# A perceiver block's tail reordered: which attention sums, numerators and output products TensorE runs around the last pair and the norms

**Profile.** One profiled execution on the slowest core, in us unless ns is written; L12 is line 12 of the kernel. 1 busy time (PEld: TensorE's weight loads), 2 busy tenths in 40 slices (PEclk: granted clock), 3 DMA queues, 4 the chain that ended last, 5 costly groups with the idle time before them and its releaser, 6 DMA issues.

```text
span 716.9 us, 18045 instructions
## 1 busy us (share of the span) xinstructions
PE 701.6 (98%) x7503; PEld 530.2 (74%) x7503; DVE 554.2 (77%) x904; ACT 478.2 (67%) x731; POOL 311.6 (43%) x117
## 2 busy tenths in 40 slices
PE   8999999999999999999999999999998999999998
PEld 3687888888888888888888888887876656654443
DVE  7767877878787887878787877889888888875552
ACT  5548778877887788788788878988857743111120
POOL 2007635755754575368337645744323426200000
PEclk9999999999999999999999999999999999999999
DMA  8533474345337344733543473356442103103301
GB/s 321 180 72 93 88 227 100 96 121 168 71 82 227 87 97 90 224 71 76 166 127 81 89 231 92 77 145 181 129 129 70 65 16 118 60 4 114 118 0 59
DMA packets 41183, 81.78 MB, mean 114 GB/s; under 512 B 21616, under 2 KB 21744, under 8 KB 39440
## 3 DMA queue, kind: packets, MB, share of 16 engines
q1 hardware_dynamic: 41104, 80.66, 40.8%
HBM read 38.38 MB, written 1.05 MB: 55 GB/s over the span
## 4 chain that ended last, share of the span: by engine, by line
PE 86%; DVE 7%; DMA 2%; ACT 2%; issue 1%; SPq 1%; POOL 0%; POOLq 0%
PE banks L331 69%; PE banks L1116 6%; PE banks L1145 6%; DMA ctx_raw<-in_ctxt 1%; DVE tile_mx L1431 1%; PE banks L1124 1%; DVE probs L1443 1%; PE banks L1129 1%; PE banks L547 1%; PE banks L467 1%; PE banks L530 1%; DVE kv_mem L1424 1%; ACT probs L1305 0%; SPq L365 0%; DVE q_all L710 0%
## 5 line engine op out<-in xcount | busy, mean ns | idle before, releaser
L1053 POOL TENSOR_TENSOR pp<-probs,pp 124x1664 f16<-124x1664 f32 x63 | 210.9, 3348 | 268.0 <-ACT pp L1301 268.0
L331 PE MATMUL banks<-wkv_hi,ctx_hi 128*124 128x256 f16 (+1 forms) x624 | 171.8, 275 | 0.0
L331 PE MATMUL banks<-wkv_hi,ctx_lo 128*124 128x256 f16 (+1 forms) x624 | 170.1, 273 | 0.0
L331 PE MATMUL banks<-wkv_lo,ctx_hi 128*124 128x256 f16 (+1 forms) x624 | 170.1, 273 | 0.0
L1431 DVE TENSOR_REDUCE tile_mx<-banks 124x128 f32<-124x1664 f32 x64 | 121.0, 1890 | 45.7 <-PE banks L1116 45.7
L331 PE MATMUL banks<-ctx_hi,wkv_hi 128*128 128x403 f16 x384 | 128.6, 335 | 1.0 <-DVE q_all L1523 1.0
L331 PE MATMUL banks<-ctx_hi,wkv_lo 128*128 128x403 f16 x384 | 128.4, 334 | 0.0
L331 PE MATMUL banks<-ctx_lo,wkv_hi 128*128 128x403 f16 x384 | 128.3, 334 | 0.0
L1443 DVE TENSOR_TENSOR probs<-banks,mx_row 124x1664 f32<-124x1664 f32 x63 | 118.3, 1878 | 2.2 <-ACT mx_row L1292 1.6
L1305 ACT ACTIVATE probs<-probs 124x1664 f32<-124x1664 f32 x63 | 100.2, 1591 | 18.8 <-DVE probs L1443 18.6
L1301 ACT CAST pp<-probs 124x1664 f16<-124x1664 f32 x63 | 99.4, 1577 | 0.0
(11 more groups left out here) (179 smaller groups left out, 1043.1 us busy)
## 6 DMA issues: line engine op xcount, KB each, us to landing
ctx_raw<-in_ctxt SPq DMA_DIRECT2D x24, 806.0 KB, 6.6
kv_mem<-kst SPq DMA_DIRECT2D x192, 100.8 KB, 2.2
kv_mem<-zt_hi SPq DMA_DIRECT2D x128, 100.8 KB, 2.2
ctx_raw<-in_we SPq DMA_DIRECT2D x8, 1024.0 KB, 4.9
kv_mem<-zt_lo SPq DMA_DIRECT2D x64, 100.8 KB, 2.2
q<-q_all SPq DMA_DIRECT2D x96, 16.0 KB, 1.9
xs<-in_x SPq DMA_DIRECT2D x4, 256.0 KB, 4.3
kv_mem<-in_wq SPq DMA_DIRECT2D x4, 256.0 KB, 6.0
```

The lines of the kernel that those rows point to most:

```text
L331: mm = nc.tensor.matmul(dst, (lh, ll)[a], (rh, rl)[b], start=first and i == 0, stop=last and i == n - 1)
L1053: nc.gpsimd.tensor_tensor(p_lo, pair_of(n), p_hi, ALU.subtract).then_inc(p_lo_ok, 1)
```

**Old kernel.**

- time, median of 3 runs: 718.84 (718.7 to 719.03)
- the profiled execution's own time: 719.14
- its span in the profile: 716.9
- PE busy: 701.6, 98% of the span
- DVE busy: 554.2, 77%
- ACT busy: 478.2, 67%
- POOL busy: 311.6, 43%
- granted TensorE clock: full in all 40 slices

**Reference program.**

```python
x = x + _L0_xattn_ref(_layernorm(x), ctx_768, ...)   # 16 heads, 1601 context tokens
x = x + _L0_attn_ref(_layernorm(x), ...)             # linear attention, below
x = x + _L0_ffn_ref(_layernorm(x), ...)              # 8 experts, top 2

# x: (8, 64, 512); linear attention with 16 heads of 32
Q = elu(x @ Wq.T + bq) + 1;  K = elu(x @ Wk.T + bk) + 1;  V = x @ Wv.T + bv
KV = einsum('bshd,bshe->bhde', K, V);  K_sum = K.sum(axis=1)
Z = 1.0 / (einsum('bshd,bhd->bsh', Q, K_sum) + 1e-06)
out = einsum('bshd,bhde,bsh->bshe', Q, KV, Z) @ Wo.T + bo
```

**Change tried.** Which work is done stays the same, but for the filler matmuls, of which 3 are left of 10. What changes is order, banks and waits:

- TensorE: `kv` of batch elements 0, 1 and 2 comes before the turning of the last pair's output rows, that of 3 right after it; the numerators of batch elements 0 to 3 (tiles 0 and 1) come around the turning of the normed rows of tiles 2 and 3. Tiles 0 and 1 are turned ahead of the values' products. The output product of tile 0 comes ahead of `kv(4)`, the others after the last numerators. `kv` has 4 pairs of banks in place of 2, and no longer waits for each `block_diagonal` in turn.
- VectorE: `block_diagonal(0)` and `(1)` come before the low parts of the last pair's turned output, `(2)` and `(3)` before the norms; `attention_rows(1)` moves ahead of the keys; the addition of tile 0's output product comes before `attention_rows(2)`.
- ScalarE: one exponential (`feature_exp(3)`) comes after the high parts of the last pair's turned output instead of before.
- POOL: the low part of the output product's weight comes before the norms, as soon as two feature maps are there; the bias is added after all eight feature maps.

```diff
+        KV_AT = (0, 2, 4, 0, 4, 6, 0, 4)
+        NUM_AT = (0, 4, 6, 0)
+        WO_AT = (2, 3, 0, 1)
...
+            pool.wait_ge(phi_ok, 2)
+            scaled_lo(pool, SPLIT)
             for n in (TT + 2, TT + 3):
                 norm_rstd(pool, n)
             pool.wait_ge(xn_ok, 2 * TT)
-            scaled_lo(pool, SPLIT)
             scaled_lo(pool, SPLIT + 1)
+            pool.wait_ge(phi_ok, 8)
             for t in range(TT):
                 add_bias(pool, bo2_row, t)
             scaled_lo(pool, SPLIT + 2)
@@ -524,86 +529,94 @@
-                if b >= 2:
-                    pe.wait_ge(bd_ok, b - 1)
                 for c in range(KD):
-                    mm = nc.tensor.matmul(banks[:, ODD + 2 * (b % 2) + c // 2, (c % 2) * (P + 1):(c % 2 + 1) * (P + 1)],
+                    mm = nc.tensor.matmul(banks[:, KV_AT[b] + c // 2, (c % 2) * (P + 1):(c % 2 + 1) * (P + 1)],
                                           phi_k[r:r + 64, t, c * P:(c + 1) * P], v_aug[t][r:r + 64, c, :], start=True, stop=True)
                 mm.then_inc(kv_full, 1)
-            def numerators(t):
...
+            def numerator(b):
...
+                if b % 2:
+                    mm.then_inc(f_full, 1)
             assert n_final % RING == 0
-            spin(banks[:, 0, :], 4)
+            kv(0)
+            kv(1)
             pe.wait_ge(ring_free, N0_LAST + n_final - 2)
-            kv(0)
-            spin(banks[:, 0, :], 6)
+            kv(2)
+            pe.wait_ge(ring_free, N0_LAST + n_final - 1)
+            spin(banks[:, ODD + 2, :], 3)
             pe.wait_ge(ring_free, N0_LAST + n_final)
             pe.wait_ge(o_ok, B * NP)
             for i in range(2):
-                ot_transposes(1, i, banks[:, i, :]).then_inc(ot_full, 1)
-            kv(1)
+                ot_transposes(1, i, banks[:, ODD + 2 + i, :]).then_inc(ot_full, 1)
+            pe.wait_ge(bd_ok, 1)
+            kv(3)
+            pe.wait_ge(bd_ok, 2)
             for i in range(2):
                 pe.wait_ge(ot_ok, i + 1)
                 mm = ot_by_wo(2, banks[:, 2, :], i)
             mm.then_inc(wo_full, 1)
             ot_by_wo(3, banks[:, 3, :]).then_inc(wo_full, 1)
-            kv(2)
-            kv(3)
+            pe.wait_ge(phi_ok, 4)
+            pe.wait_ge(bd_ok, 4)
+            for b in range(3):
+                numerator(b)
             for t in (2, 3):
                 pe.wait_ge(xn_ok, TT + t + 1)
-                rows_to_zt(t, banks[:, t, :]).then_inc(zt_full, 1)
-            numerators(0)
+                rows_to_zt(t, banks[:, ODD + t, :]).then_inc(zt_full, 1)
+            numerator(3)
             for t in (2, 3):
                 pe.wait_ge(zt_ok, t - 1)
                 zt_by(w_slots[1], t, banks[:, t, :]).then_inc(k_full, 1)
-            pe.wait_ge(bd_ok, 4)
+            pe.wait_ge(a_ok, 2)
             for i in range(2):
                 queries(1, i, banks[:, ODD + i, :]).then_inc(q_full, 1)
-            pe.wait_ge(a_ok, 1)
+            for t in range(2):
+                rows_to_zt(t, banks[:, ODD + 2 + t, :]).then_inc(zt_full, 1)
             for t in (2, 3):
                 zt_by(w_slots[2], t, banks[:, t - 2, :]).then_inc(v_full, 1)
+            def output(t):
+                pe.wait_ge(zt_ok, 2 + t + 1)
+                zt_by(w_slots[4], t, banks[:, WO_AT[t], :]).then_inc(wo_full, 1)
+            pe.wait_ge(lo2_ok, 5)
+            pe.wait_ge(lin_ok, 2)
+            output(0)
             pe.wait_ge(lin_ok, 4)
             kv(4)
+            pe.wait_ge(zt_ok, 4)
             kv(5)
-            numerators(1)
             kv(6)
+            pe.wait_ge(bd_ok, 5)
             kv(7)
-            numerators(2)
-            pe.wait_ge(bd_ok, B)
-            for t in range(2):
-                rows_to_zt(t, banks[:, ODD + t, :]).then_inc(zt_full, 1)
-            numerators(3)
-            pe.wait_ge(lo2_ok, 5)
+            pe.wait_ge(phi_ok, 8)
+            pe.wait_ge(bd_ok, 6)
+            numerator(4)
+            numerator(5)
+            pe.wait_ge(bd_ok, 8)
+            numerator(6)
+            numerator(7)
+            pe.wait_ge(a_ok, 3)
+            rows_to_zt(2, banks[:, ODD + 2, :]).then_inc(zt_full, 1)
+            output(1)
+            pe.wait_ge(a_ok, 4)
+            rows_to_zt(3, banks[:, ODD + 3, :]).then_inc(zt_full, 1)
+            output(2)
             def normed(t):
                 pe.wait_ge(xn_ok, 2 * TT + t + 1)
                 rows_to_zt(t, banks[:, ODD + t, :]).then_inc(zt_full, 1)
-            for t in range(TT):
-                if t < 2:
-                    pe.wait_ge(a_ok, 3 + t)
-                    rows_to_zt(2 + t, banks[:, ODD + 2 + t, :]).then_inc(zt_full, 1)
-                pe.wait_ge(zt_ok, 2 + t + 1)
-                zt_by(w_slots[4], t, banks[:, t, :]).then_inc(wo_full, 1)
-                if t == 2:
-                    normed(0)
+            normed(0)
+            output(3)
@@ -667,24 +680,29 @@
...
+            feature_exp(act, 3)
             scale_stage(act, SPLIT + 1)
             scaled_hi(act, SPLIT + 1)
...
+            for n, t in enumerate((2, 3)):
+                turned_high(n, t, ODD + t)
+            feature_exp(act, 4)
+            feature_exp(act, 5)
+            for t in range(2):
+                turned_high(2 + t, t, ODD + 2 + t)
+            feature_exp(act, 6)
+            feature_exp(act, 7)
...
         def tail_vector(dve):
             dve.wait_ge(ring_free, after_final(("q2", 1)))
-            minimum(3)
-            for t in (2, 3):
-                d = nc.vector.memset(v_aug[t][:, :, P:P + 1], 1.0)
-            d.then_inc(ones_ok, 1)
-            for i in range(2):
-                dve.wait_ge(ot_hi_ok, i + 1)
-                ot_low(1, i, banks[:, i, :]).then_inc(ot_ok, 1)
-            for i in range(2):
-                feature(dve, 2 + i, phi_q[:, 2 * i:2 * i + 2, 0:256])
@@ -822,11 +831,21 @@
             block_diagonal(0)
             block_diagonal(1)
+            minimum(3)
+            for t in (2, 3):
+                d = nc.vector.memset(v_aug[t][:, :, P:P + 1], 1.0)
+            d.then_inc(ones_ok, 1)
+            for i in range(2):
+                dve.wait_ge(ot_hi_ok, i + 1)
+                ot_low(1, i, banks[:, ODD + 2 + i, :]).then_inc(ot_ok, 1)
+            for i in range(2):
+                feature(dve, 2 + i, phi_q[:, 2 * i:2 * i + 2, 0:256])
+            block_diagonal(2)
+            block_diagonal(3)
             norm_all((2, 3), TT, 0, 1.0 / WS ** 2)
-            block_diagonal(2)
-            zt_lows((2, 3), lambda t: t, 0)
-            block_diagonal(3)
+            zt_lows((2, 3), lambda t: ODD + t, 0)
             attention_rows(0)
+            attention_rows(1)
...
             queries_in(0)
             feature(dve, 5, phi_k[:, 3, :])
             queries_in(1)
+            zt_lows((0,), lambda t: ODD + 2 + t, 2)
             feature(dve, 6, phi_q[:, 0:2, 256:512])
             values_in(2)
             feature(dve, 7, phi_q[:, 2:4, 256:512])
             values_in(3)
-            block_diagonal(4)
-            block_diagonal(5)
-            attention_rows(1)
-            block_diagonal(6)
-            block_diagonal(7)
+            zt_lows((1,), lambda t: ODD + 2 + t, 3)
+            for b in range(4, B):
+                block_diagonal(b)
+            def added(t):
+                dve.wait_ge(xb_ok, TT + t + 1)
+                dve.wait_ge(wo_full, 2 + t + 1)
+                add_rows(t, banks[:, WO_AT[t], :], 1.0 / WS).then_inc(x_ok, 1)
+                dve.wait_ge(x_ok, 2 + t + 1)
+            added(0)
             attention_rows(2)
-            zt_lows((0, 1), lambda t: ODD + t, 2)
             attention_rows(3)
+            norm_stats(dve, 0, 2 * TT)
             zt_lows((2,), lambda t: ODD + t, 4)
-            dve.wait_ge(xb_ok, 2 * TT)
-            def added(t):
-                dve.wait_ge(wo_full, 2 + t + 1)
-                add_rows(t, banks[:, t, :], 1.0 / WS).then_inc(x_ok, 1)
-                dve.wait_ge(x_ok, 2 + t + 1)
-            for t in range(TT - 1):
-                added(t)
-                if t == 2:
-                    norm_rows(dve, 1, 2 * TT + 1)
-                norm_stats(dve, t, 2 * TT + t)
-                if t == 0:
-                    zt_lows((3,), lambda t: ODD + t, 5)
-                elif t == 1:
-                    norm_rows(dve, 0, 2 * TT)
+            added(1)
+            norm_stats(dve, 1, 2 * TT + 1)
+            norm_rows(dve, 0, 2 * TT)
+            zt_lows((3,), lambda t: ODD + t, 5)
+            added(2)
+            norm_rows(dve, 1, 2 * TT + 1)
+            norm_stats(dve, 2, 2 * TT + 2)
             zt_lows((0,), lambda t: ODD + t, 2 + TT)
             norm_rows(dve, 2, 3 * TT - 2)
             added(3)
@@ -1399,7 +1416,7 @@
-                    if final and g >= 4:
+                    if final and 4 <= g < NP - 1:
                         feature_exp(act, g - 4)
```

(35 more changed lines are left out.)

**Effect.** The edit hardly moved the run time (-0.21%).

The changed kernel takes 717.76 us (median of 22 runs, 716.74 to 718.75) against 718.93 (22 runs, 718.7 to 720.73). The medians are 1.17 us apart and the means 1.53 (717.70 against 719.23). The ratio is 0.9979, 95% interval 0.9973 to 0.9985: 1.1 to 1.9 us faster, 1.5 in the middle (718.93 x 0.0021). The profiled execution took 716.74, its span is 714.7, PE is busy for 699.7 of it, and the granted TensorE clock is full throughout, as before.

The account below looks back on a forecast made before the run. The prediction took TensorE to bound the tail. Its terms, 1.55 + 0.3 us minus a few tenths for new waits, were given as a gain of 1.7, for 717.1 us, range 716.1 to 718.6.

Parts of the forecast that it names:

- A pair of numerators, 1.55 us, leaves the gapless stretch: TensorE, tail: tile 1's numerators newly come ahead of 589.7, where the keys' products began, worth 1.55 us on the chain.
- What pays for it are the fillers: TensorE before 589.7: holes to fill are fillers (4 in about 0.87 us, 6 in 1.40) and normed-row waits (0.73, 0.34).
- The keys begin 0.2 to 0.4 us earlier: TensorE, start of the keys' products: 0.2 to 0.4 us earlier, as sums 2 and 3 no longer follow the products.
- three sums and three fillers hold up the turning of the last pair by 0.5: TensorE, before the last pair's output is turned: work now standing ahead delays that turning by about 0.5 us.
- The wait of 0.5 us before the last gating product shrinks to 0.2: TensorE, before the last gating product: a wait of about 0.5 us, where low parts came late, should shrink to 0.2.
- The sum, 1.55 + 0.3 minus a few tenths: Whole kernel: 1.55 + 0.3 minus a few tenths for new waits, given as a gain of 1.7 us.
- A few tenths go to new waits: TensorE waits where VectorE is just in time with additions, norms and low parts: a few tenths of a us lost.
- POOL's move is slack: POOL: first weight part (4.08 us) now clear of the norms' roots; bias no longer collides with queries' features, which was slack.
- The fear that POOL and the block diagonals hold back the last pair's low parts by 3 us: Last pair's low parts held back, norms' chain out by over 3 us: about 720.2 us; chance of ending slower 0.09.

**Why the prediction held, and which of its steps failed.**

The main cause: TensorE bounds the tail, and the change takes three numerators out of the time behind the norms, in which TensorE has next to no gap: the two of tile 1, and one of the two that stood between the turning of the normed rows and the keys. They now run while TensorE has to wait for the norms, and sums that stood there fill the earlier wait for the last pair. With the numerators of tiles 0 and 1 alone put back to where they were, and fillers in the hole they leave, the tail (from the last pair's value products to the last addition) went from 139.44 to 141.59 us; it was 141.37 before the change. The other edits of the change, which stayed in that run, won nothing by themselves; they make room for the move, and which of them are needed was not tested one by one. The forecast was 717.1 (716.1 to 718.6), a gain of 1.7; measured were 717.76, medians 1.17 apart, a ratio worth 1.5 us (1.1 to 1.9), and 1.93 between the marks of the two profiles. The mechanism was right, and the size came out close partly because misses offset each other, as the steps show.

Step by step:

- *A pair of numerators, 1.55 us, leaves the gapless stretch.* Held. A pair is 1.55 on the chain, and the stretch behind the keys' start is 1.49 shorter after the change. The near match is in part luck: a new wait of 0.39 was made up by 0.33 that the prediction had not named. The four late sums and four late numerators, each kind in one run, take 6.20 (from 608.05 to 614.25) where two pairs of each took 6.38 (2 x 1.64 + 2 x 1.55), and the turning of tiles 0 and 1 takes 0.87 in place of 1.02.
- *What pays for it are the fillers.* Held. Seven of ten went: on the chain they had been 0.87 and 1.40 us; the three that are left are a row of 0.82. Three sums took their time, and the numerators the time that two of those sums had before the norms.
- *The keys begin 0.2 to 0.4 us earlier.* The size nearly held, 0.44, but the reason failed. The prediction had three sums and three fillers hold up the turning of the last pair by 0.5. Its start is 3.92 us behind the last value products both before (576.31 - 572.39) and after (575.99 - 572.07). Three sums took 2.27, not three times the 1.09 of a lone one on the chain, and TensorE still had to wait 0.43 for ScalarE's scaled outputs, which bound this start. What begins the keys earlier is that one numerator (1.04 on the chain) stands between the turned rows and the keys and not a pair (1.55): 0.51 us, less 0.07 by which the second turning starts later behind the mark (15.18 against 15.11).
- *The wait of 0.5 us before the last gating product shrinks to 0.2.* Failed: 0.52 before and 0.52 after. That wait is a chain that starts with TensorE's own turning of the last tile, then a high part on ScalarE (0.59) and a low part on VectorE (0.70), and only the gating products of three tiles lie beside it. Nothing in the change touches that. The prediction put the wait down to low parts that came late; they come late because the turning they follow does.
- *The sum, 1.55 + 0.3 minus a few tenths.* It has one term of 0.3 where the text names two of that size, the earlier keys and the shorter gating wait. Measured between the marks: 1.55 for the pair, 0.44 for the keys, nothing for the gating wait, 0.39 lost to the new wait and 0.33 won by the longer runs and the turning, 1.93 in all.
- *A few tenths go to new waits.* Held: one wait of 0.39, for VectorE's division, before tile 2 is turned. With tile 0's output product put back behind the numerators that wait goes and another of 0.29 comes; the tail was 139.56, so this part of the change is worth 0.1 us.
- *POOL's move is slack.* Held. With POOL's weight parts and bias put back alone the tail was 139.43 and the ratio to the kernel before 0.9975 (0.9966 to 0.9985), though VectorE's minimum behind the keys went from 0.43 to 3.33 us. The Trainium skill, "SBUF — State Buffer", section "SBUF: two separate sides", says of the port pair that VectorE and GpSimd share that, of two instructions that need it, whichever starts first has it for the whole instruction. The trace agrees: the minimum began 1.02 us into POOL's 4.07 us instruction and ended 0.28 us after it. The fear that POOL and the block diagonals hold back the last pair's low parts by 3 us didn't come true: both diagonals (575.02 to 576.70) ran while the turning was awaited, beside POOL's instruction (573.03 to 577.12) and at their usual 0.41 a piece, and only the minimum behind them was held up, 0.78 in place of 0.40.

The 1.93 us of the tail and the 1.5 us of the ratio differ by what lies outside the tail. In two profiles of the changed kernel the tail was the same to 0.01 us, while the time ahead of it differed by 0.42 and the time behind the last addition, in which the output is written, by 0.69 (3.19 and 3.88). Before the change that last piece was 3.14 in the one profile. In the profiles of the four edited kernels it was 3.16, 3.18, 3.21 and 4.24, and the time ahead of the tail lay between 572.05 and 572.66. Whether the new order makes a longer end more frequent, or it is chance, stays open.

**What to carry to other kernels.**

Where the bound engine runs fillers or waits in one stretch and has no gap in a later one, look for later work whose inputs are there long before, or can be, and move that. Here the inputs of tile 1's numerators (1.55 us) were complete at 590.3 us before the change, when VectorE had made the fourth block diagonal, and TensorE came to them at 607.0. That was still too late for the wait for the norms, which ends at 586.5: the sums and VectorE's block diagonals had to move too, and the fourth diagonal is now complete at 582.0, ahead of the numerators at 583.8. Moving tile 0's output product within the gapless stretch was worth 0.1 us, and freeing POOL and VectorE where they had slack 0.0. Compare such changes from mark to mark in the trace: here the tail repeated to 0.01 us in two profiles of the changed kernel, while its whole time spread over 2 us.

**What was not expected of the hardware.**

- Here work moved out of a hole cost more than its own time. With the four numerators back in their old places and the hole before the normed rows left empty, TensorE was idle for 2.37 us, and the granted clock fell from 1.00 to 0.50 (2.4 to 1.2 GHz) behind the first turning that followed, for about three microseconds of work; with nine fillers (2.11 us) in the hole it stayed at 1.00. The tails were 143.02 and 141.59. The Trainium skill, "TensorE: Matmul & The Clock Gate", Part 1, says that the clock gate is set by how busy TensorE has been recently; the trace agrees. The median of the run with the empty hole was 2.5 us above the changed kernel's on the same chip (720.86 against 718.34), less than the 3.58 of the profiles; the profiled execution was the slowest of the eleven. In nine of the eleven the granted clock over the whole execution was 0.997 or 0.998, and in the other two (719.06 and 720.49 us) 1.000, while in the changed kernel beside them it was 0.999 or 1.000 in all. So the clock seems to have fallen in most executions and not in all; only one of them has a trace.
- Sums in one run are cheaper than single ones: rows of one, two, three and four sums took 1.16, 1.71, 2.27 and 3.31 us, that is 0.76 each in a run of three and 0.83 in the run of four.
